# An adaLN transformer block with mixture of experts on eight cores: one mask product per head, row maxima transposed by TensorE, one-step normalisation, and GpSimd work behind the normalisations

**Trace summary.** The page is one execution under the profiler, slowest core; times in us unless marked ns, Lnnn a source line. Parts: engine busy times, 40 slices in busy tenths (PEclk is TensorE's granted clock), DMA queues, the critical chain, the costliest instruction groups (busy, mean ns, idle before and its releaser), DMA issues.

```text
span 153.4 us, 1974 instructions; the slowest of 8 cores (148.4 to 153.4 us)
## 1 busy us (share of the span) xinstructions
PE 139.3 (91%) x696; PEld 92.4 (60%) x696; DVE 76.9 (50%) x193; ACT 54.1 (35%) x120; POOL 56.8 (37%) x66
## 2 busy tenths in 40 slices
PE   3799969999999999875999999999985999999992
PEld 1365646764666555423666774546432889999882
DVE  6883694333313012475438694350126279676562
ACT  3033212231232421102211434455420585777730
POOL 5845960111071750059999940000004100014330
PEclk9999855555555555899555555555579689999999
DMA  3779423000000012000400000000000000000001
GB/s 60 174 201 297 171 103 137 0 0 2 0 2 0 0 33 108 0 0 0 139 0 0 4 0 0 0 0 0 0 4 0 0 0 0 6 0 0 0 0 34
DMA packets 3049, 5.66 MB, mean 37 GB/s; under 512 B 592, under 2 KB 1888, under 8 KB 3040
## 3 DMA queue, kind: packets, MB, share of 16 engines
q1 hardware_dynamic: 2896, 5.48, 11.8%
q10 hardware_dynamic: 144, 0.07, 0.2%
HBM read 5.41 MB, written 0.13 MB: 36 GB/s over the span
## 4 chain that ended last, share of the span: by engine, by line
PE 47%; issue 20%; POOL 16%; DVE 10%; ACT 3%; DMA 2%; POOLq 1%; SPq 0%; DVEq 0%; ACTq 0%
POOL W_low L304 8%; PE bank L982 7%; POOL W_high L301 6%; PE bank L1025 6%; PE bank L836 4%; PE bank L869 4%; PE bank L834 3%; PE bank L760 3%; PE bank L904 3%; DMA cols<-in_cols 2%; PE bank L837 2%; PE bank L835 2%; DVE shift_cols L611 1%; POOL rstd L296 1%; PE bank L872 1%
## 5 line engine op out<-in xcount | busy, mean ns | idle before, releaser
L596 DVE TENSOR_REDUCE neg_max<-bank 128x3 f32<-128x384 f32 (+1 forms) x32 | 19.7, 624 | 30.9 <-PE bank L837 19.1
L760 PE MATMUL bank<-mask_qk,ident_bf 128*128 128x512 bf16 (+3 forms) x70 | 24.6, 434 | 2.5 <-POOL mask_kq L290 2.5
L422 ACT ACTIVATE probs<-bank 128x384 f32<-128x384 f32 (+1 forms) x32 | 16.9, 543 | 28.1 <-PE bank L870 15.8
L304 POOL TENSOR_TENSOR W_low<-W,W_high 128x1024 fp32r<-128x1024 f32 x8 | 18.8, 2351 | 0.6
L296 POOL TENSOR_TENSOR rstd<-var_eps,minus_half 128x2 f32<-128x2 f32 x4 | 2.8, 708 | 39.1 <-DVE var_eps L517 39.1
L301 POOL TENSOR_TENSOR W_high<-W,one 128x1024 fp32r<-128x1024 f32 x8 | 15.1, 1893 | 3.7 <-DMA W<-in_experts 3.7
L476 ACT ACTIVATE probs<-bank,cols 128x256 f32<-128x256 f32 x32 | 13.3, 465 | 5.4 <-PE bank L982 5.4
L760 PEld LDWEIGHTS bank<-mask_qk,ident_bf 128*128 128x128 bf16 x70 | 7.8, 113 | 12.2 <-issue 5.8
L703 DVE TENSOR_TENSOR k_stack<-probs,q_stack 128x512 fp32r<-128x512 f32 x16 | 11.7, 737 | 5.5 <-ACT q_stack L483 5.3
L334 POOL TENSOR_SCALAR_AFFINE_SELECT probs<-probs 128x256 f32<-128x256 f32 x12 | 4.6, 407 | 23.2 <-ACT probs L422 23.2
L617 DVE RECIPROCAL y_inv<-bank 128x8 f32<-128x8 f32 x8 | 1.6, 205 | 21.3 <-PE bank L917 21.3
(11 more groups left out here) (189 smaller groups left out, 294.9 us busy)
## 6 DMA issues: line engine op xcount, KB each, us to landing
W<-in_experts SPq DMA_DIRECT2D x8, 512.0 KB, 5.2
wmod<-in_L_wmod SPq DMA_DIRECT2D x1, 256.0 KB, 4.5
w_in<-in_w_in SPq DMA_DIRECT2D x1, 192.0 KB, 4.1
w_in<-in_L_ffn_w_qkv SPq DMA_DIRECT2D x1, 192.0 KB, 6.3
rows_bc<-in_rows SPq DMA_DIRECT2D x1, 132.0 KB, 5.2
x_in<-in_x SPq DMA_DIRECT2D x1, 128.0 KB, 2.5
wmod<-in_L_wmod SPq DMA_DIRECT2D x1, 128.0 KB, 3.4
w_out<-in_L_attn_Wo SPq DMA_DIRECT2D x1, 64.0 KB, 4.2
```

Of the source, the lines that this page charges most:

```text
L304: pool.tensor_tensor(W_parts[1][:, e, :], W[:, e % W_RING, :], W_parts[0][:, e, :], ALU.subtract).then_inc(w_low, 1)
L422: act.activation(p[:, 0:width], col_bank[n % 2][:, 0:width], ACT.Exp, scale=SCALE).then_inc(cols_free, 1)
L596: dve.tensor_reduce(neg_max[L][:, n // GH, 0:blocks, n % GH], src, AX.X, ALU.max, negate=True).then_inc(rows_free, 1)
L760: pe.matmul(ps[:, 0:P * m], ident_bf[:, :], mask_qk[:, None, :].to_broadcast([P, m, P]), start=True, stop=True)
```

**Old kernel.**

- median of 3 runs: 154.75 us (153.86 to 154.76)
- span of the profiled execution, slowest core: 153.4 us (the cores span 148.4 to 153.4 us)
- busy: PE 139.3 (91%), PEld 92.4 (60%), DVE 76.9 (50%), ACT 54.1 (35%), POOL 56.8 (37%)
- chain of waits, by engine: PE 47%, issue 20%, POOL 16%, DVE 10%, ACT 3%
- attention 0, heads in steady order (23.9 to 44.6 us): PE busy 20.70 of 20.70 us, granted clock 0.50
- attention 1, late heads (90 to 110 us): PE busy 20.00 of 20.00 us, granted clock 0.50
- row maxima (L596): 32 reductions, 19.7 us busy, mean 624 ns
- expert weight splits (L301, L304): 8 of each, mean 1893 and 2351 ns, on POOL

**Task.**

```python
mod = (silu(c) @ wmod).reshape(8, 6, 1, 128)      # sa, ca, ga, sb, cb, gb
h = layernorm(x) * (1 + ca) + sa
# attention 0: 16 heads of 8, causal
att = einsum('bhqd,bhkd->bhqk', q, k) / sqrt(8)
att = softmax(where(tril, att, -inf))
x = x + ga * ((att @ v) @ Wo + bo)
f = layernorm(x) * (1 + cb) + sb
# the block: attention 1 (no mask), then the experts
f2 = f + softmax(scores(LN1(f))) @ v @ w_o + b_o
logits = LN2(f2) @ gate_w + gate_b                # top 2 of 8, softmax of the two
moe = sum_e ew[e] * (relu(h @ W1[e] + b1[e]) @ W2[e] + b2[e])
out = x + gb * (f2 + moe)
```

**Modification.**

- attention 0: one product writes the mask over both diagonal blocks of a head (256 columns, strided), before the two score products, which then accumulate onto it. The same for the key-side scores of heads 12 to 15.
- The row maximum is reduced straight into a zeroed tile `peak` (two reductions a head in attention 0). split_max is gone from VectorE; ScalarE copies the negated, rounded maxima into both spare columns of shift_cols, and shift_queries gets two float32 products of `peak` with the identity, so that -rounded(max) + max - max, with a row of -1 in k, gives the same shift.
- normalize subtracts the mean and multiplies by the reciprocal deviation in one instruction, after both are there.
- GpSimd waits for the first normalisation before most of its set-up, and for that of attention 1 before f_bo and the splits of the last five experts.
- ScalarE, no longer VectorE, fills the placement matrices; the filler products read a zeroed tile `warm`; ScalarE does the exponentials of a step ahead of its shift_out, and TensorE scores_cols ahead of shift_queries.

```diff
-                for t in range(NT): dve.tensor_scalar(xc[n], src, mean, None, ALU.subtract)
-                dve.wait_ge(rstd_done, n + 1)
-                for t in range(NT): dve.tensor_scalar(xn[n], xc[n], rstd, None, ALU.mult)
+                dve.wait_ge(aggr_done, n * NT + NT)
+                dve.wait_ge(rstd_done, n + 1)
+                for t in range(NT): dve.tensor_scalar(xn[n], src, mean, rstd, ALU.subtract, ALU.mult)
...
-            for n in range(2):
-                pool.memset(shift_cols[n][:, :, :, :].bitcast(F32), 0.0).then_inc(consts, 1)
-            rstd_of(0)
-            for L in range(2):
-                ... v_pad[L] cleared
+            clear_values(0)
+            rstd_of(0)
+            pool.wait_ge(norm_done, NT)
+            for n in range(2):
+                pool.memset(peak[n][:, :, :, :], 0.0).then_inc(shift_zeroed, 1)
+                pool.memset(shift_cols[n][:, :, :, :].bitcast(F32), 0.0).then_inc(shift_zeroed, 1)
+            clear_values(1)
...
             rstd_of(1)
             rstd_of(2)
+            pool.wait_ge(norm_done, 2 * NT)
             pool.wait_ge(f_done, NT)
...
-                dve.tensor_reduce(neg_max[L][:, n // GH, 0:blocks, n % GH], src, AX.X, ALU.max, negate=True)
-            def split_max(L, g):   # tensor_tensor min, tensor_copy to SHIFT_HI, tensor_tensor subtract to SHIFT_LO
+                src, to = row_bank[n % 2], peak[g % 2][:, :, c, SHIFT_LO:SHIFT_LO + 1]
                 if L == 0:
+                    dve.tensor_reduce(to[:, 0, :], src[:, 0:P], AX.X, ALU.max).then_inc(rows_free, 1)
+                    dve.tensor_reduce(to[:, 1, :], src[:, P:3 * P], AX.X, ALU.max).then_inc(rows_free, 1)
+                else:
+                    dve.tensor_reduce(to[:, :, 0], src[:, :].rearrange("p (t k) -> p t k", t=NT), AX.X, ALU.max).then_inc(rows_free, 2)
...
+            def shift_split(L, g):
+                act.wait_ge(rows_free, 2 * (L * HEADS + GH * g + GH))
+                act.activation(shift_cols[g % 2][:, :, :, SHIFT_HI:SHIFT_LO + 1],
+                               peak[g % 2][:, :, :, SHIFT_LO:SHIFT_LO + 1].to_broadcast([P, NT, GH, 2]), ACT.Copy,
+                               scale=-1.0).then_inc(shift_rounded, 1)
...
-                    pe.matmul(ps[:, 0:P], q[:, 0:P], k[:, 0:P], start=True, ...)
-                    pe.matmul(ps[:, 0:P], ident_bf[:, :], mask_qk[:, :], start=False, ...)
-                    pe.matmul(ps[:, P:3 * P], q[:, P:T], k[:, :], start=True, ...)
-                    ins = pe.matmul(ps[:, 2 * P:3 * P], ident_bf[:, :], mask_qk[:, :], start=False, ...)
+                    pe.matmul(over_diagonals(ps), ident_bf[:, :], mask_qk[:, None, :].to_broadcast([P, NT, P]), start=True, stop=True)
+                    pe.matmul(ps[:, 0:P], q[:, 0:P], k[:, 0:P], start=False, ...)
+                    ins = pe.matmul(ps[:, P:3 * P], q[:, P:T], k[:, :], start=False, ...)
...
                 pe.matmul(turn_bank[:, 0:T], ident_r[:, :], q_stack[L][:, g, :], start=True, stop=True)
-                pe.wait_ge(shift_lo, L * GROUPS + g + 1)
+                pe.wait_ge(shift_rounded, L * GROUPS + g + 1)
                 for t in range(NT):
-                    ins = pe.matmul(turn_bank[...], shift_cols[g % 2][:, t, :, :], ident_r[:, :], start=False, ...)
+                    pe.matmul(turn_bank[...], shift_cols[g % 2][:, t, :, :], ident_r[:, :], start=False, ...)
+                    ins = pe.matmul(turn_bank[...], peak[g % 2][:, t, :, :], ident[:, :], start=False, ...)
...
-                    if n in SHIFTED_AT:
-                        shift_queries(L, SHIFTED_AT[n])
                     for h in SECOND_AT.get(n, ()):
                         scores_cols(L, h)
+                    if n in SHIFTED_AT:
+                        shift_queries(L, SHIFTED_AT[n])
```

More of the change, by code:

```diff
@@ L94, in build @@
         ident_bf = sb("ident_bf", [P, P], BF16)
+        warm = sb("warm", [P, P], BF16)
         mask_qk = sb("mask_qk", [P, P], BF16)
@@ L123, in build @@
         rstd = sb("rstd", [P, 4, NT])
-        xc = {n: sb(f"xc{n}", [P, NT, C]) for n in (0, 2, 3)}
         xn = {n: sb(f"xn{n}", [P, NT, C]) for n in (0, 2, 3)}
@@ L140, in build @@
         q_shift = [sb(f"q_shift{L}", [P, GROUPS, T], F32R) for L in range(2)]
-        neg_max = [sb(f"neg_max{L}", [P, GROUPS, 3, GH]) for L in range(2)]
+        peak = [sb(f"peak{n}", [P, NT, GH, 32]) for n in range(2)]
         shift_cols = [sb(f"shift_cols{n}", [P, NT, GH, 32], F32R) for n in range(2)]
@@ L201, in build @@
         pool_setup, consts = sem("pool_setup"), sem("consts")
-        zeroed, placed = sem("zeroed"), sem("placed")
+        zeroed, placed, ident_rounded = sem("zeroed"), sem("placed"), sem("ident_rounded")
         silu_exp, silu_step, silu_done = sem("silu_exp"), sem("silu_step"), sem("silu_done")
@@ L212, in build @@
         q_placed, k_placed, q_stacked, k_stacked = sem("q_placed"), sem("k_placed"), sem("q_stacked"), sem("k_stacked")
-        rows_full, rows_free, max_min = sem("rows_full"), sem("rows_free"), sem("max_min")
-        shift_hi, shift_lo = sem("shift_hi"), sem("shift_lo")
+        rows_full, rows_free = sem("rows_full"), sem("rows_free")
+        warm_zeroed, shift_zeroed, shift_rounded = sem("warm_zeroed"), sem("shift_zeroed"), sem("shift_rounded")
         shift_full, shift_done = sem("shift_full"), sem("shift_done")
@@ L252, in build @@
         LATE = 16 * len(late)
-        CONSTS, EARLY_CONSTS = 9, 4
+        CONSTS, EARLY_CONSTS = 6, 4
         block = ctx.enter_context(nc.Block())
@@ L311, in accumulate, with clear_values @@
                 pool.tensor_tensor(moe[:, :], weighted[:, 0, :] if e == 1 else moe[:, :], weighted[:, e, :], ALU.add).then_inc(acc_done, 1)
-            for n in range(2):
-                pool.memset(shift_cols[n][:, :, :, :].bitcast(F32), 0.0).then_inc(consts, 1)
-            rstd_of(0)
-            for L in range(2):
+            def clear_values(L):
                 pool.memset(v_pad[L][:, :, :, :], 0.0).then_inc(v_zeroed, 1)
@@ L382, in _ @@
             act.activation(silu_e[:, :], cols[:, C_COL:C_COL + 1], ACT.Exp, scale=-1.0).then_inc(silu_exp, 1)
+            act.wait_ge(zeroed, len(COPIES_OF))
+            act.wait_ge(pool_setup, 2)
+            for name in COPIES_OF:
+                o = copies_of(name, place[name][:, :, :])
+                i = ident[:, :].rearrange("p (h d) -> p h d", d=HD)[:, :, None, :].to_broadcast(list(o.shape))
+                act.activation(o, i, ACT.Copy).then_inc(placed, 1)
+            act.activation(ident_r[:, :], ident[:, :], ACT.Copy).then_inc(ident_rounded, 1)
             def hT_out(L):
@@ L408, in v_out @@
                                ACT.Copy).then_inc(v_done, 1)
+            def shift_split(L, g):
+                act.wait_ge(rows_free, 2 * (L * HEADS + GH * g + GH))
+                if L * GROUPS + g >= 2:
+                    act.wait_ge(shift_full, L * GROUPS + g - 1)
+                act.activation(shift_cols[g % 2][:, :, :, SHIFT_HI:SHIFT_LO + 1],
+                               peak[g % 2][:, :, :, SHIFT_LO:SHIFT_LO + 1].to_broadcast([P, NT, GH, 2]), ACT.Copy,
+                               scale=-1.0).then_inc(shift_rounded, 1)
             def shift_out(L, g):
@@ L452, in attention @@
                             act.activation(q_stack[L][:, 1, :], q_bank[:, 0:T], ACT.Copy).then_inc(q_stacked, 1)
+                    for h in SECOND_AT.get(n, ()):
+                        exps(L, h)
+                    if n in SPLIT_AT:
+                        shift_split(L, SPLIT_AT[n])
                     if n in SHIFTED_AT:
                         shift_out(L, SHIFTED_AT[n])
-                    for h in SECOND_AT.get(n, ()):
-                        exps(L, h)
                     if n in Y_OUT_AT:
@@ L505, in _ @@
         def _(dve):
+            dve.memset(warm[:, :], 0.0).then_inc(warm_zeroed, 1)
             for name in COPIES_OF:
@@ L519, in normalize @@
             def normalize(n, src):
+                dve.wait_ge(aggr_done, n * NT + NT)
+                dve.wait_ge(rstd_done, n + 1)
                 for t in range(NT):
-                    dve.tensor_scalar(xc[n][:, t, :], src[:, t, :], mean_var[:, n, t, 0:1], None, ALU.subtract).then_inc(centred, 1)
-                dve.wait_ge(rstd_done, n + 1)
-                dve.wait_ge(centred, (n + 1) * NT)
-                for t in range(NT):
-                    dve.tensor_scalar(xn[n][:, t, :], xc[n][:, t, :], rstd[:, n, t:t + 1], None, ALU.mult).then_inc(norm_done, 1)
+                    dve.tensor_scalar(xn[n][:, t, :], src[:, t, :], mean_var[:, n, t, 0:1], rstd[:, n, t:t + 1],
+                                      ALU.subtract, ALU.mult).then_inc(norm_done, 1)
             def hT_out(L):
@@ L552, in _ @@
             hT_out(0)
[L554 to L560, removed]
             def modulation_step(n):
@@ L592, in row_max @@
             def row_max(L, n):
+                g, c = divmod(n, GH)
                 dve.wait_ge(rows_full, L * HEADS + n + 1)
```

(58 more changed lines are left out.)

**Outcome.** The kernel now needs 6.1% less time.

| | before | after |
|---|---|---|
| median, us | 154.76 (153.86 to 155.92, 5 runs) | 145.43 (144.34 to 145.57, 5 runs) |
| ratio | | 0.9387, 95% interval 0.9293 to 0.948 |
| span of the profiled execution, slowest core | 153.4 (core 4) | 142.5 (core 3) |
| PE busy, us | 139.3 | 128.7 |
| DVE busy, us | 76.9 | 62.1 |

The account below looks back on a forecast made before the run. It took TensorE's list as the limit in both attentions, so products saved or added there count in full: -1.1 - 1.4 - 2.0 - 5.2 + 7.7 + 0.5 = -1.5 us, so 153.2 us, range 149.0 to 156.6.

Parts of the forecast that it names:

- 0.33 us a head for the masks: Attention scores: one mask for two and a shorter long score product save 0.33 us a head, about 5.2 us in all.
- The sixteen float32 products of the row maxima: TensorE, both attentions: sixteen added products of 128 columns cost 0.43 to 0.55 us each, about 7.7 us.
- VectorE's split: TensorE's idle wait while VectorE split the first maxima, now ScalarE's work: 1.4 us saved.
- The 0.5 us that was added for key-side scores close behind their shift: Last group of heads: key-side scores now follow their shift closely, costing some 0.5 us over both attentions.
- to grow by 3.9 us: Attention 1: half of the float32 products' 7.7 us falls there, with no masks to save.
- The first normalisation: Start of the kernel: dropping the separate subtraction ahead of it, on the chain, saves about 1.1 us.
- The normalisation of attention 1: Its instructions took 2.58 us beside GpSimd's weight splitting; with GpSimd held back, some 0.5 us: 2.0 us saved.

**Why the prediction was right in direction and wrong in size.**

**The main cause of the result.** The kernel went from 154.8 to 145.4 us because the causal masks of attention 0 no longer stand between the query-side scores of one head and the key-side scores of an earlier one. These two sides use different groups of 32 rows of TensorE's array, and with no full-array product between them they run side by side: a head at the lower clock (0.50 granted) took 1.15 us instead of 2.18 us, on about ten heads. With the masks put back behind the scores, and all else as changed, the kernel took 155.58 us; attention 0 went from 42.5 to 53.5 us on the slowest cores, and from 43.44 to 52.51 us between two cores with the same mean granted clock of 0.61. With the masks in front but a filler product of 128 columns between the two sides it took 154.63 us. With two mask products instead of one, both in front, it took 145.35 us, so their number does not count.

The Trainium skill, "TensorE: Matmul & The Clock Gate", the section "Why this matters for your kernels", states that products over at most 32 rows placed in distinct row groups run concurrently and start within 4 ns of one another; the trace agrees (both sides start at 29.13 us, to its 0.01 us). The Trainium skill, "TensorEngine Tiling (Array Packing)", Key Properties, adds that changing the tiling mode drains TensorE; the trace agrees in kind: with two masks in front, the second starts 0.11 us behind the first, and the 32-row product behind it only 0.24 us later. Most of the 0.9 us that the filler costs a head is not this but the lost overlap, as the key side then takes its 0.61 us alone (31.01 to 31.62 us).

**The step that failed: 0.33 us a head for the masks.** The prediction held that each product saved or added counts with its own duration, so it added up the masks' own (two of 287 ns for one of 414 ns) and 0.17 us for the long score product, 5.2 us over all heads. What the masks cost was the overlap of the two sides: about 1.0 us a head at the lower clock. Undoing just that edit made the kernel 10 us slower, and attention 0 9 to 11 us longer. Durations by line could not show it: the score products last 0.47, 0.52, 0.58 and 0.30 us after, 0.47, 0.58, 0.58 and 0.30 before. What changed is the distance between starts, and the trace of the kernel before had it: where no mask or filler intervened it showed the pattern already (a key-side product at 23.86 us and the next head's query-side one at 23.87 us), and in attention 1, without masks, the two sides started within 0.2 us of each other wherever no full-array product stood between them, most within 0.01 us (95.01 and 95.02 us).

**The sixteen float32 products of the row maxima: right in size.** They were priced at 7.7 us, against 1.4 us for VectorE's split, so the kernel with the row maxima as before should have taken about 139 us; it took 139.49. The products add about 0.95 us to each of the eight shifts at the lower clock (in attention 1 a shift with its products went from 0.70 to 1.65 us). TensorE's wait for the first maxima of attention 0 fell from 1.37 us to 0.4 us on the slowest cores. ScalarE's split and TensorE's products of the maxima thus lose about 6 us net, which the masks' gain hides. The 0.5 us that was added for key-side scores close behind their shift was not measured by itself.

**Attention 1: the sum was short of one wait and of the new order.** It was to grow by 3.9 us, and grew by 0.4 us on the slowest cores (44.7 to 45.1 us) and by 0.1 us on core 0, whose mean granted clock in it was 0.65 in both executions (43.32 to 43.43 us). The prediction took the wait on VectorE from the slowest core alone, whose clock had already fallen when its first shift of attention 1 came, so that TensorE had no idle time there. On a core that was still at the full clock, TensorE was waiting, while VectorE's two small instructions took 1.93 and 1.81 us, each until GpSimd's weight split ended:

```profile
82.25 0.69 PE L856 MATMUL bank<-ident_r,shift_cols 128*128 128x128 f32 x2 [2.31 <-DVE shift_cols L611]
```

```profile
78.41 1.93 DVE L609 CAST shift_cols<-neg_max 128x8 fp32r<-128x8 f32 x1
80.38 1.81 DVE L611 TENSOR_TENSOR shift_cols<-neg_max,shift_cols 128x8 fp32r<-128x8 f32 x1
```

```profile
77.96 2.35 POOL L304 TENSOR_TENSOR W_low<-W,W_high 128x1024 fp32r<-128x1024 f32 x1
80.28 1.88 POOL L301 TENSOR_TENSOR W_high<-W,one 128x1024 fp32r<-128x1024 f32 x1
```

The change moved this work to ScalarE, and no such wait is left after it: on core 0, 1.9 us of waiting for VectorE became 0.3 us of waiting for ScalarE.

The second term is the main cause once more. Before, shift_queries, whose products use the whole array, stood between the two sides on two heads of attention 1; now it comes behind both. One of these heads on the slowest cores, before, where the key side runs alone from 91.58 to 92.30 us, then after, where both sides start together and the shift follows:

```profile
91.12 0.52 PE L856 MATMUL bank<-ident_r,shift_cols 128*128 128x128 f32 x2
91.58 0.58 PE L877 MATMUL bank<-q_shift,k_stack 32*128 32x256 f32 x1
91.96 0.41 PE L878 MATMUL bank<-q_shift,k_stack 32*128 32x256 f32 x1
92.30 0.50 PE L760 MATMUL bank<-mask_qk,ident_bf 128*128 128x384 bf16 x1
```

```profile
77.51 0.58 PE L856 MATMUL bank<-k_stack,q_stack 32*128 32x256 f32 x1
77.51 0.58 PE L894 MATMUL bank<-q_shift,k_stack 32*128 32x256 f32 x1
77.89 0.41 PE L857 MATMUL bank<-k_stack,q_stack 32*128 32x256 f32 x1
77.89 0.41 PE L895 MATMUL bank<-q_shift,k_stack 32*128 32x256 f32 x1
78.23 0.58 PE L870 MATMUL bank<-q_stack,ident_r 128*128 128x256 f32 x1
```

That is 0.72 us a head, about 1.4 us on the two. Together with the wait it makes up about 3 us of the 3.8 us that are missing on core 0. On the slowest cores there was no such wait to save, but the core of after had a higher mean clock in attention 1 (0.62 against 0.54). The new order was not tried by itself; this is read from the traces.

**The norms: right between the attentions, missed at the end.** The first normalisation was to give 1.1 us, and the start became 0.8 us shorter. The normalisation of attention 1 was to give 2.0 us by holding GpSimd back, and gave 1.9; with GpSimd's wait taken out the stage took 7.6 us again instead of 5.7. The last norm has no such wait, and there the one-step form loses: the subtraction is no longer done while GpSimd computes the reciprocal deviation, and the pair runs beside GpSimd's next two products. VectorE and GpSimd there, after:

```profile
106.29 1.46 DVE L552 TENSOR_SCALAR xn<-xf,mean_var,rstd 128x128 f32<-128x128 f32 x2 [0.89 <-POOL rstd L296]
```

```profile
106.15 0.72 POOL L372 TENSOR_TENSOR xf_gb<-xf,mod 128x256 f32<-128x256 f32 x1
106.95 0.72 POOL L375 TENSOR_TENSOR base<-x,xf_gb 128x256 f32<-128x256 f32 x1
```

The pair took 0.93 us before and takes 1.46 us now, and the stage grew by 0.6 us (6.5 to 7.1 us on cores at the full clock). That this overlap is what stretched the pair was not tried in this norm.

The Trainium skill, "GPSIMD Engine Reference", section 1, "Specifications", says that GpSimd shares its SBUF interfaces with VectorE, with contention for VectorE instructions in a two-port mode or with two SBUF inputs. The traces show such contention, though not the mode: the normalising pair of attention 1 took 2.51 us with GpSimd at work and 0.60 us without.

**What to carry to other kernels.**

Where small products use different row groups of TensorE, look at the distances between starts in its timeline, not at the durations by line, and count every full-array product (a mask, a filler, a transpose) that stands between two of them as lost overlap: here 0.9 us for a product that adds 0.1 us next to others of its kind. An additive mask can go first, with the scores accumulating onto it, and other full-array work can follow the pair. Price the parts of a compound change singly: this one gained 9 to 11 us with one part and gave about 6 us back with another. And read the waits of more than one core, as a core at the full clock waits where the slowest one does not.

**What the runs showed of the hardware.**

- Cores that do the same work ran at very different granted clocks. In one execution of the changed kernel two cores had 1.00 (2.4 GHz) throughout attention 1 and needed 32.5 us for it, while the others fell to 0.50 (1.2 GHz) on the way and needed 41.0 to 46.3 us; the two ended at 129 us, the slowest at 142.5 us. In the kernel before all cores were within 148.4 to 153.4 us. With two mask products in front, one core kept the full clock through attention 0 and took 30.6 us for it instead of 42.6. The metric is the slowest core, so it sees none of this.
- From 23.9 to 44.6 us of the kernel before, TensorE was busy all the time, at a granted clock of 0.50.
- Small VectorE copies and products between SBUF tiles of 8 elements a partition, 0.17 us when GpSimd is idle, took up to 2.2 us under GpSimd's weight splits: each ended within 0.1 us of the end of the split that was running. The reductions from PSUM were not stretched: 0.56 us with the splits running beside them and without.
